# Attention scores: the two low-part matmuls of each step on 64 rows each, one on either half of the partitions

**Profile.** How to read it: one execution, slowest core, us unless ns; L and a number is a source line. 1 busy time by engine, 2 the same in 40 slices (tenths; PEclk the granted TensorE clock), 3 DMA queues, 4 the chain that set the end, 5 groups by cost and what they waited for, 6 DMA issues and landing times. The chain is left out here.

```text
span 5534.1 us, 75548 instructions
## 1 busy us (share of the span) xinstructions
PE 4918.6 (89%) x23936; PEld 3698.1 (67%) x23936; DVE 4475.2 (81%) x7803; ACT 3606.5 (65%) x7666; POOL 2436.8 (44%) x1540
## 2 busy tenths in 40 slices
PE   7999899999999996767777779898989989998987
PEld 6888788888888884555555545555555555555655
DVE  4333588888888885677767789999999999999998
ACT  3333577777777773333222258888888888788877
POOL 1000000000000002343344358888888888879897
PEclk9999999999999998888888889999999999999999
DMA  5665433333333332233222234444444444444443
GB/s 188 208 213 196 129 91 92 92 92 91 88 89 86 90 92 93 95 105 104 91 91 91 91 122 135 139 142 139 145 143 139 146 136 150 132 145 136 147 133 121
DMA packets 471612, 684.72 MB, mean 124 GB/s; under 512 B 99889, under 2 KB 230961, under 8 KB 471218
## 3 DMA queue, kind: packets, MB, share of 16 engines
q1 hardware_dynamic: 471218, 679.89, 39.5%
HBM read 478.43 MB, written 201.33 MB: 123 GB/s over the span
## 5 line engine op out<-in xcount | busy, mean ns | idle before, releaser
L1616 PE MATMUL p_bank<-p_g_h,p_win 128*128 128x512 f32 (+1 forms) x3328 | 1453.9, 437 | 152.3 <-POOL p_g_l L1344 77.7
L1616 PE MATMUL p_bank<-p_g_l,p_win 128*128 128x512 f32 (+1 forms) x3328 | 1347.3, 405 | 0.0
L1354 POOL TENSOR_TENSOR p_total<-p_total,p_bent 128x512 f32<-128x512 f32 x800 | 1127.8, 1420 | 246.5 <-ACT p_bent L1420 246.5
L1616 PEld LDWEIGHTS p_bank<-p_g_h,p_win 128*128 128x128 f32 (+1 forms) x3328 | 649.3, 195 | 520.8 <-issue 263.1
L605 DVE TENSOR_REDUCE p_nmax<-p_score 128x1 f32<-128x1024 f32 x512 | 627.2, 1225 | 165.8 <-PE p_score L484 165.7
L572 ACT ACTIVATE p_e_h<-p_turned 128x512 fp32r<-128x512 f32 x1024 | 556.7, 597 | 290.2 <-PE p_turned L496 290.0
L1344 POOL TENSOR_TENSOR p_g_l<-p_full,p_g_h 128x512 fp32r<-128x512 f32 (+1 forms) x416 | 688.1, 1654 | 102.0 <-ACT p_g_h L1387 87.6
L1616 PEld LDWEIGHTS p_bank<-p_g_l,p_win 128*128 128x128 f32 (+1 forms) x3328 | 653.7, 196 | 106.8
L855 POOL MEMSET p_ident<- 128x128 f32 x1 | 0.2, 205 | 1525.6 <-POOLq L362 1525.6
L612 DVE TENSOR_TENSOR p_e_l<-p_turned,p_e_h 128x512 fp32r<-128x512 f32 x1024 | 656.0, 682 | 11.1 <-ACT p_e_h L572 2.1
L562 ACT ACTIVATE p_expd<-p_score,p_nmax 128x1024 f32<-128x1024 f32 x512 | 574.3, 1122 | 11.0 <-DVE p_nmax L605 11.0
(11 more groups left out here) (196 smaller groups left out, 8501.8 us busy)
## 6 DMA issues: line engine op xcount, KB each, us to landing
p_win<-chosen SPq DMA_DIRECT2D x416, 256.0 KB, 2.8
p_win<-chosen SPq DMA_DIRECT2D x416, 192.0 KB, 3.1
p_f_win<-feat_rows SPq DMA_DIRECT2D x208, 256.0 KB, 3.7
p_f_win<-feat_rows SPq DMA_DIRECT2D x208, 192.0 KB, 4.1
p_x_tok<-in_x SPq DMA_DIRECT2D x16, 2048.0 KB, 10.8
qk_hi<-p_qk_out SPq DMA_DIRECT2D x64, 512.0 KB, 2.7
qk_lo<-p_qk_out SPq DMA_DIRECT2D x64, 512.0 KB, 3.6
v_split<-p_v_out SPq DMA_DIRECT2D x64, 512.0 KB, 3.2
```

The costliest lines, as they stand in the source:

```text
L1354: pool.tensor_tensor(row, row, bent[:, g, j - 1, :], ALU.add).then_inc(pool_added, 1)
L1616: ins = pe.matmul(bank[:, g, j, :], win[rows, v % 2, c, t * P:(t + 1) * P], gg[rows, v % 2, c, :], start=c == 0 and part == 0, stop=c == 1 ...
```

**Starting point.**

| what | value |
|---|---|
| median of 3 runs | 5527.1 us (5525.05 to 5530.7) |
| the profiled execution | 5535.87 us, span 5534.1 us |
| TensorE matmul busy | 4918.6 us (89%) |
| VectorE busy | 4475.2 us (81%) |
| ScalarE busy | 3606.5 us (65%) |
| GpSimd busy | 2436.8 us (44%) |
| DMA, mean | 124 GB/s |

**Reference program.**

```python
# layer 0, after a group norm of x
qkv = einsum('bhwc,cd->bhwd', x, w_qkv)
q, k, v = split(qkv, 3)                       # each to (8, 8 heads, 64, 1024)
sim = einsum('bndi,bndj->bnij', q * SCALE, k)  # 64 matrices of 1024 x 1024
attn = softmax(sim, axis=-1)
out = einsum('bnij,bndj->bnid', attn, v)
y = group_norm_like(out @ w_out + b_out);  x = x + y
# layer 1: similarity of all pairs of tokens, argmax per frame, gather, a
# convolution of 7 taps, layer norm, leaky relu, mean; x = x + that
```

**Modification.** The zeroed half of `q_l0` goes, with its memset and its semaphore. `q_ll` holds the low part of q on both halves. A new tile `k_h2` holds, on partitions 64 to 127, the high part of the keys 512 to 1023. The two low-part matmuls of a step are then taken over 64 rows each: one reads partitions 0 to 63 and writes the first half of the scores (one PSUM bank), the other reads partitions 64 to 127 and writes the second half (another bank). They stand behind the two high-part matmuls, where high and low took turns before. A head's load has seven transfers instead of five.

```diff
-        q_l0 = sb("q_l0", [P, 2, N], F32R)
+        q_ll = sb("q_ll", [P, 2, N], F32R)
+        k_h2 = sb("k_h2", [P, 2, HALF], F32R)
...
                 for at, row, dst, src in ((0, k_row, k_st, qk_hi), (D, k_row, k_st, qk_lo),
                                           (0, q_row, q_hh, qk_hi), (D, q_row, q_hh, qk_hi),
-                                          (0, q_row, q_l0, qk_lo)):
+                                          (0, q_row, q_ll, qk_lo), (D, q_row, q_ll, qk_lo)):
                     sp.dma_start(dst[at:at + D, k, :].bitcast(F32), src[bass.ds(row, D), :]).then_inc(kq_loaded[k], 16)
+                sp.dma_start(k_h2[D:P, k, :].bitcast(F32), qk_hi[bass.ds(k_row, D), HALF:N]).then_inc(kq_loaded[k], 16)
...
-                            sp.wait_ge(scored, STEPS * (g + k))
+                            sp.wait_ge(scored, 2 * STEPS * (g + k))
...
                 for j in range(2):
-                    for part, q in enumerate((q_hh, q_l0)):
-                        ins = pe.matmul(score[:, s % 2, j * HALF:(j + 1) * HALF], q[:, k, s * P:(s + 1) * P],
-                                        k_st[:, k, j * HALF:(j + 1) * HALF], start=part == 0, stop=part == 1)
-                ins.then_inc(scored, 1)
+                    pe.matmul(score[:, s % 2, j * HALF:(j + 1) * HALF], q_hh[:, k, s * P:(s + 1) * P],
+                              k_st[:, k, j * HALF:(j + 1) * HALF], start=True, stop=False)
+                pe.matmul(score[:, s % 2, 0:HALF], q_ll[0:D, k, s * P:(s + 1) * P], k_st[0:D, k, 0:HALF],
+                          start=False, stop=True).then_inc(scored, 1)
+                pe.matmul(score[:, s % 2, HALF:N], q_ll[D:P, k, s * P:(s + 1) * P], k_h2[D:P, k, :],
+                          start=False, stop=True).then_inc(scored, 1)
...
-                dve.wait_ge(scored, n + 1)
+                dve.wait_ge(scored, 2 * n + 2)
...
-            dve.memset(q_l0[D:P, :, :].bitcast(F32), 0.0).then_inc(zeroed, 1)
```

More of the change, by code:

```diff
@@ L391, in attention_phase @@
         consts = sem("consts")
-        zeroed = sem("zeroed")
         kq_loaded = [sem("kq_loaded0"), sem("kq_loaded1")]
@@ L477, in scores @@
                 if s == 0:
-                    pe.wait_ge(kq_loaded[k], 80 * (g // 2 + 1) if isinstance(g, int) else (g + 2 - k) * 40)
+                    pe.wait_ge(kq_loaded[k], 112 * (g // 2 + 1))
                 if not (isinstance(n, int) and n < 2):
@@ L544, in _ @@
             pe.wait_ge(consts, 5)
-            pe.wait_ge(zeroed, 1)
             scores(0, 0, 0)
```

**After the run.** Run time went up by 1.4%.

The changed kernel takes 5607.7 us (median of 4 runs, 5603.69 to 5613.25) against 5528.9 us for the kernel before in the same runs. The ratio is 1.0142 with a 95% interval of 1.0124 to 1.016. The two profiled executions are 5605.85 and 5535.87 us, 70 us apart and not 78.8, since the profiled one of the kernel before is 7 us above its median.

A forecast was written before the change was run, and what follows sets the result against it. TensorE was taken to bound attention. The pair at 0.64 us against 0.46 us adds 0.18 us per step, 512 x 0.18 = 92 us, with transfers off the path: 5620 us predicted, between 5555 and 5665.

The forecast's parts named there:

- 92 us more: Attention steps: 0.18 us more per step, 512 x 0.18 = 92 us.
- TensorE sets the time of attention: Attention phase: TensorE busy for all 300 us, so a step's change in length reaches the end nearly whole, 512 times.
- The two low matmuls overlap: Attention step: the low parts run side by side on two array halves, as the convolution's four 32-row matmuls do.
- The changes of height cost more than the overlap saves: Attention step: the pair makes both changes of form every step, 0.64 us against 0.46 now, 0.18 us more.
- The entry of 0.32 us: Convolution phase: the four 32-row matmuls start 0.32 us after the full matmul ahead, and not 0.23.
- another height: TensorE seems to empty before matmuls of another height start, and the weights are not loaded ahead.
- the 0.64 us for the group with its two changes: Convolution's 32-row group: 1.10 us less two full matmuls of 0.23 leaves 0.64 us, taken over for attention's pair.
- The strongest way to the other side: Gaps around the 32-row group are its own waits; pair saves 118 us, about 5410 us; faster by over 0.2%: 0.15.
- The transfers: Loads per head: 1664 KB instead of 1280 KB lie off the path, DMA being busy for 0.36 of the time.
- the first head's load: Load of the first head: may cost 1 or 2 us.

**Why the prediction was right, and which term was too large.**

The prediction was 5620 us, slower, and the kernel took 5607.7 us, 78.8 us more than before; 92 us more had been summed for the steps. In the two traces attention grew by 67 us, so the sum was 25 us too large, while the whole time missed by only 12. That the total came this close is in part luck: about 12 of the 78.8 us lie outside the 67. The two traces are 70 us apart, 3 of them outside attention, and the medians another 9; what these 12 come from was not found.

**The main cause.** Each step now goes from matmuls of 128 rows to a pair of 64 rows and back, and TensorE starts late at both changes, with no weights loaded ahead. Over these two changes a step loses 0.36 us: 0.10 us between the last high-part matmul and the pair (0.33 us instead of 0.23), whose weights are loaded only when the pair starts; 0.20 us between the pair and the transposes (0.43 instead of 0.23); and 0.06 us in the transposes. The pair saves 0.23 us, one slot of two. The balance is 0.13 us per step, and the attention phase grew by 67 us over its 512 steps (1499.7 to 1566.7 us). With both low matmuls back on 128 rows, and with the new order, the second semaphore increment and the larger load all kept, the kernel took 5535.97 us, 1.0005 (0.9995 to 1.0015) of the time before. With the 64-row matmuls in an order that changes height four times per step instead of two, so that they cannot overlap, it took 5926.4 us. With two changes and both low matmuls on one half, which do not overlap either, it took 5727.4: 199 us over 512 steps with two further changes each, 0.19 us per change.

**TensorE sets the time of attention: right.** It was busy for 300 of 300 us before and after, at a granted clock of 1.00. VectorE fell from 265 to 257 us in 300, so it followed.

**The two low matmuls overlap: right.** Both start within 0.01 us of each other and take 0.50 us. Put on one half of the partitions they started 0.34 us apart, the transposes came 0.66 us after the first and not 0.43, and attention took 1685.9 us, 119 us more than with the pair (the kernel 5727.4 us).

**The changes of height cost more than the overlap saves: right.** It was read from four 32-row matmuls of the convolution phase, which took 0.64 us with both changes. The entry of 0.32 us and the next start after 0.45 us were found again as 0.33 and 0.43 us. The Trainium skill states the rule in "TensorEngine Tiling (Array Packing)", section "Key Properties": changing the tiling mode, and not just the tile, drains TensorE. The trace agrees, with idle times of 0.37 and 0.25 us on the weight side before the pair and before the transposes; that TensorE empties then is read from these starts, no row records it. Between two matmuls of the same height the weight side did not stop: with both low matmuls on one half, the second one's weights were loaded 0.24 us ahead of it (at 1499.72 for a start at 1499.96). That matmul still came 0.34 us after the first, which is what follows a change. One word of the prediction was too wide: it spoke of matmuls of "another height", but matmuls of 97 and of 128 rows follow each other in the convolution at 0.22 to 0.24 us, without this cost.

**What was mis-sized: the 0.64 us for the group with its two changes.** This was the term taken over from the four 32-row matmuls, against 0.46 us for two low parts in a row. The pair measured 0.59 us: 0.33 us from the last high part to it and 0.43 to the transposes, less the high part's own slot of 0.23, and 0.06 in the transposes. So the loss is 0.13 and not 0.18 us per step, and 67 and not 92 us. The convolution's group is followed by full matmuls, of which the second comes 0.33 us after the first, 0.10 us late. Here transposes follow; they took 0.85 instead of 0.79 us up to the next matmul, 0.06 us. That is 0.04 of the 0.05 us. With the pair moved ahead of the high parts, full matmuls followed it: the two of them took 0.57 us instead of 0.46, the transposes 0.79 again, and attention in the trace was 12 us longer (1579.0 against 1566.7); the whole times, 1.0158 and 1.0142 of the kernel before, are too near for the noise to tell apart.

**The strongest way to the other side did not happen.** It held that the gaps around the 32-row group came from its own waits, so that the pair would save 118 us and the kernel take 5410 us. In attention no wait stands between the high parts and the pair, and the pair starts 0.33 us behind them all the same; with the pair moved ahead, the high parts follow it without a wait and start 0.43 us behind it.

**The transfers: right.** 1664 KB per head instead of 1280 KB raised the DMA share from 0.36 to 0.42, and the kernel with both low matmuls back on 128 rows, which kept the larger load and had a share of 0.44, lost nothing that could be measured. TensorE's wait for the first head's load grew from 14.0 to 15.7 us.

**What to carry to other kernels.**

Before two small matmuls are put side by side on parts of the array, look at what stands around them: here a group of another height cost 0.36 us for entering and leaving, against 0.23 us for the slot of 512 columns that it saved. An estimate from these rows: two pairs in a row between two changes would take 0.59 + 0.23 = 0.82 us against 4 x 0.23 = 0.92, so the overlap would begin to pay there; this was not run. Here the kernel before had a similar group in another phase. The 0.64 us for it were read from the distance between the full matmuls on both sides, and not from its own duration of 0.51 us.

**What the runs showed of the hardware.**

- In a run of 512-column matmuls of one height each starts about 0.23 us after the one ahead. The second of a run is late, 0.34 us after the first behind a change between 128 and 64 rows and 0.31 us also behind transposes in the kernel before, where nothing changes height. One that stands between two changes between 64 and 128 rows keeps the next one waiting for 0.42 to 0.44 us, whether it has 64 or 128 rows itself (the kernel with high and low in turns). That a full matmul pays this too was not expected.
- Not every change in the number of rows costs this. In the convolution of the kernel before, matmuls of 97 and of 128 rows take turns, each 0.22 to 0.24 us after the one ahead, as if all had one height:

```profile
4008.38 0.40 PE L1616 MATMUL p_bank<-p_g_l,p_win 97*128 97x512 f32 x1
4008.61 0.40 PE L1616 MATMUL p_bank<-p_g_h,p_win 128*128 128x512 f32 x1
4008.85 0.39 PE L1616 MATMUL p_bank<-p_g_l,p_win 128*128 128x512 f32 x1
4009.07 0.40 PE L1616 MATMUL p_bank<-p_g_h,p_win 97*128 97x512 f32 x1
```

- "TensorE: Matmul & The Clock Gate" of the Trainium skill, section "The mechanism", says that matmuls on different row groups overlap and that they end in order. The starts agree (1507.97 and 1507.97, in other steps 0.01 us apart). VectorE's wait for the scores is put down to the second low matmul 317 times and to the first 191 times, so this trace does not order the two ends.
- The second increment of the semaphore per step cost nothing that could be measured: 1.0005 (0.9995 to 1.0015) with both increments and full height.
